# Start of an attention and FFN kernel: where tiles are centred, how x is loaded, dummies, orders and banks

## The edit

Tiles 1, 2 and 3 are centred on GpSimd and not on VectorE (tile 0 stays), with the means in SBUF and no longer in PSUM. x comes in transfers of tiles 0 and 1, and of 2 and 3; before it was tile 0, and the other three. There are 8 dummies of 512 columns ahead of the first transpose (7 before), and 17 of 256 columns in four places after it (9 before). ScalarE's square root waits for the statistics and not for the centred tiles. The four instruction lists, the order of the weights' transfers, BANK, BEFORE and PROJECTED are new. No arithmetic on the data is added or left out. The diff, cut:

```diff
-WARM_UPS = 7
-
-
-X_LOADS = [(0,), (1, 2, 3)]
+WARM_UPS = 8
+
+
+X_LOADS = [(0, 1), (2, 3)]
...
+        moments = sbuf("moments", [TILES, 2])
...
-        moments = aside[:, 0:2 * TILES].rearrange("p (t a) -> p t a", a=2)
-        rough, quotient, deviation = (aside[:, (i + 2) * TILES:(i + 3) * TILES] for i in range(3))
+        rough, quotient, deviation = (aside[:, i * TILES:(i + 1) * TILES] for i in range(3))
...
             load_x(0)
-            load_x(1)
+            load_x(2)
             load_first(0)
             load_first(1)
             load_rope()
...
             load_w(W_Q)
             load_w(W_Q + 1)
             load_w(W_Q + 2)
+            load_w(W_Q + 3)
             load_w(W_O)
-            load_w(W_Q + 3)
+            load_w(W_O + 2)
+            load_w(W_O + 1)
+            load_t(GATE)
+            load_t(UP)
             load_t(DOWN)
-            load_w(W_O + 1)
-            load_w(W_O + 2)
-            load_t(UP)
             load_w(W_O + 3)
-            load_t(GATE)
...
             pe.wait_ge(warm_set, 1)
             warm_up(WARM_UPS)
             turn_x(0)
+            warm_up(3, 256)
+            turn_x(1)
             warm_up(4, 256)
-            turn_x(1)
+            turn_x(2)
+            warm_up(6, 256)
+            by_high("k0", HIGH[0:1])
             warm_up(2, 256)
-            by_high("k0", HIGH[0:1])
-            warm_up(1, 256)
-            turn_x(2)
+            turn_x(3)
             warm_up(2, 256)
+            by_high("k1", HIGH[0:2])
             by_high("k0", HIGH[1:2])
-            turn_x(3)
             by_high("k0", HIGH[2:])
-            by_high("k1", HIGH[0:2])
+            by_high("k2", HIGH[0:2])
+            by_low("k0")
+            by_high("k2", HIGH[2:])
             by_high("k1", HIGH[2:])
-            by_low("k0")
+            by_high("k3", HIGH[0:2])
             by_low("k1")
-            by_high("k2", HIGH[0:2])
-            by_high("k2", HIGH[2:])
-            by_high("k3", HIGH[0:2])
+            by_low("k2")
             by_high("k3", HIGH[2:])
+            by_high("v2")
+            by_low("k3")
+            by_high("v1")
+            by_low("v2")
+            by_low("v1")
             by_high("v0")
-            by_low("k2")
-            by_high("v2")
             by_low("v0")
...
-            by_high("q2")
+            turn_k()
             sum_state(0)
-            by_low("q2")
-            turn_k()
             sum_state(1)
             turn_q(0)
             by_high("q3")
+            score(0)
             by_low("q3")
             turn_q(1)
-            score(0)
             from_state(0)
+            turn_q(2)
+            from_own(0)
             score(1)
+            score(2)
             from_state(1)
-            from_own(0)
-            turn_q(2)
             from_own(1)
+            total(UP)
+            from_state(2)
             turn_o(0)
-            from_state(2)
             turn_q(3)
-            score(2)
-            total(UP)
+            from_own(2)
             turn_o(1)
             score(3)
-            from_own(2)
             from_state(3)
             from_own(3)
             total(GATE)
+            add_y(0)
             turn_o(2)
-            add_y(0)
+            up(0)
+            turn_o(3)
             total(DOWN)
             add_y(1)
-            up(0)
             up(1)
             gate(0)
-            turn_o(3)
             gate(1)
             turn_hidden(0)
             add_y(2)
...
             statistics(0)
             centre(0)
             statistics(1)
-            centre(1)
             statistics(2)
-            centre(2)
             statistics(3)
-            centre(3)
             input_lo(0)
             input_lo(1)
+            input_lo(2)
             deviations()
-            input_lo(2)
             input_lo(3)
             rotate(0)
             add_sine(0)
             rotate(1)
...
             def roots():
-                for t in range(TILES):
-                    act.wait_ge(centred[t], 1)
+                act.wait_ge(moments_done, TILES)
                 s.activation(root, moments[:, :, 1], ACT.Sqrt, bias=eps, scale=0.25).then_inc(root_done, 1)
 
             def quarters():
-                for t in range(TILES):
-                    act.wait_ge(centred[t], 1)
+                act.wait_ge(moments_done, TILES)
                 act.wait_ge(constants_set, 2)
                 s.activation(quarter, moments[:, :, 1], ACT.Identity, bias=neg_eps, scale=-0.25).then_inc(quarter_done, 1)
 
...
+            def centre(t):
+                pool.wait_ge(moments_done, t + 1)
+                p.tensor_scalar(xc[:, t], x_in[:, t], moments[:, t, 0:1], -1.0, ALU.subtract, ALU.mult
+                                ).then_inc(centred[t], 1)
...
+            centre(1)
+            centre(2)
+            centre(3)
             split_first_lo(0)
             split_first_lo(1)
             negate_sine()
             scale_rope(0)
             scale_rope(1)
             scale_rope(2)
+            split_lo(W_V)
+            scale_rope(3)
+            split_lo(W_Q)
+            split_lo(W_Q + 1)
+            split_lo(W_Q + 2)
+            set_ones()
             halve()
-            split_lo(W_V)
-            split_lo(W_Q)
-            scale_rope(3)
-            split_lo(W_Q + 1)
-            set_ones()
-            split_lo(W_Q + 2)
+            split_lo(W_O)
             split_lo(W_Q + 3)
-            split_lo(W_O)
             split_lo(W_O + 1)
             round_t(UP)
             round_t(GATE)
```

More of the change, by code:

```diff
@@ L36 @@
 BANK = {
[5 rows of a table removed]
[5 rows of a table added]
 }
 BEFORE = {
[7 rows of a table removed]
[7 rows of a table added]
 }
-PROJECTED = ["k0", "k1", "k2", "v0", "v1", "k3", "v2", "v3", "q0", "q1", "q2", "q3"]
+PROJECTED = ["k0", "k1", "k2", "k3", "v2", "v1", "v0", "q0", "v3", "q2", "q1", "q3"]
 TURNED = ["K", "Q0", "Q1", "Q2", "O0", "Q3", "O1", "O2", "O3", "H0", "H1"]
@@ L432, in _ @@
             turn_x(0)
+            warm_up(3, 256)
+            turn_x(1)
             warm_up(4, 256)
-            turn_x(1)
+            turn_x(2)
+            warm_up(6, 256)
+            by_high("k0", HIGH[0:1])
             warm_up(2, 256)
-            by_high("k0", HIGH[0:1])
-            warm_up(1, 256)
-            turn_x(2)
+            turn_x(3)
             warm_up(2, 256)
+            by_high("k1", HIGH[0:2])
             by_high("k0", HIGH[1:2])
-            turn_x(3)
             by_high("k0", HIGH[2:])
-            by_high("k1", HIGH[0:2])
+            by_high("k2", HIGH[0:2])
+            by_low("k0")
+            by_high("k2", HIGH[2:])
             by_high("k1", HIGH[2:])
-            by_low("k0")
+            by_high("k3", HIGH[0:2])
             by_low("k1")
-            by_high("k2", HIGH[0:2])
-            by_high("k2", HIGH[2:])
-            by_high("k3", HIGH[0:2])
+            by_low("k2")
             by_high("k3", HIGH[2:])
+            by_high("v2")
[3 more added lines that the diff above has]
+            by_low("v1")
             by_high("v0")
-            by_low("k2")
-            by_high("v2")
             by_low("v0")
[L455 to L458, removed]
+            by_high("q0")
+            by_high("q1")
+            by_low("q0")
             by_high("v3")
             by_low("v3")
-            by_high("q0")
-            by_low("q0")
-            by_high("q1")
+            by_high("q2")
+            by_low("q2")
             by_low("q1")
-            by_high("q2")
+            turn_k()
             sum_state(0)
-            by_low("q2")
-            turn_k()
             sum_state(1)
@@ L640, in _ @@
             rotate(1)
+            add_sine(1)
             feature(0)
-            add_sine(1)
             rotate(2)
@@ L649, in _ @@
             rotate(4)
+            feature(3)
             add_sine(4)
-            feature(3)
             rotate(5)
@@ L655, in _ @@
             rotate(6)
+            add_sine(6)
             feature(5)
-            add_sine(6)
+            mask_scores(0)
+            feature(6)
             rotate(7)
-            mask_scores(0)
             add_sine(7)
+            normalise(0)
             mask_scores(1)
-            feature(6)
-            normalise(0)
+            mask_scores(2)
             feature(7)
+            rescale(UP)
             normalise(1)
-            mask_scores(2)
+            normalise(2)
+            mask_scores(3)
             output_lo(0)
-            rescale(UP)
-            mask_scores(3)
-            normalise(2)
+            output_lo(1)
             rescale(GATE)
-            output_lo(1)
+            normalise(3)
             rescale(DOWN)
             output_lo(2)
-            normalise(3)
             hidden_up(0)
@@ L774, in _ @@
             input_hi(1)
+            roots()
             split_first(1)
             input_hi(2)
-            roots()
+            input_hi(3)
             quarters()
-            input_hi(3)
             load_functions()
@@ L784, in _ @@
             split_w(W_Q + 1)
```

(26 more changed lines are left out.)

## The program it belongs to

```python
xn = layernorm(x)                                   # x: 2 x 512 x 256
q, k, v = xn @ Wq.T, xn @ Wk.T, xn @ Wv.T           # 16, 4 and 4 heads of 128
q, k = rope(q), rope(k)
qf, kf = elu(q) + 1, elu(k) + 1
state, z = cumsum(kf (x) v), cumsum(kf)             # causal linear attention
attn = (qf . state) / (qf . z + 1e-6) @ Wo.T
scale = mean(abs(w)) + 1e-8                          # for each w of up, gate, down
w = clip(round(w / scale), -1, 1) * scale
ffn = (silu(xn @ w_up.T) * (xn @ w_gate.T)) @ w_down.T
out = x + attn + ffn
```

## Baseline

| | us |
|---|---|
| median of 2 runs | 64.75 (64.15 and 65.36) |
| profiled execution, time | 64.44 |
| its span, first to last instruction, slowest core | 62.6 |
| spans of cores 0 to 7 | 61.6, 61.6, 62.6, 62.0, 61.2, 62.5, 62.1, 61.7 |
| mean granted TensorE clock of cores 0 to 7 | 0.945, 0.951, 0.921, 0.946, 0.954, 0.927, 0.927, 0.954 |
| PE busy, by the page | 56.5 (91%) |
| VectorE, ScalarE, GpSimd busy | 41.7, 45.4, 33.3 |

### One profiled run, no edit

One profiled execution on the slowest core, in us unless ns is written; L12 is line 12 of the kernel. 1 busy time (PEld: TensorE's weight loads), 2 busy tenths in 40 slices (PEclk: granted clock), 3 DMA queues, 4 the chain that ended last, 5 costly groups with the idle time before them and its releaser, 6 DMA issues.

```text
span 62.0 us, 976 instructions; the slowest of 8 cores (61.2 to 62.6 us)
## 1 busy us (share of the span) xinstructions
PE 56.5 (91%) x322; PEld 46.7 (75%) x322; DVE 41.7 (67%) x93; ACT 45.4 (73%) x65; POOL 33.3 (54%) x30
## 2 busy tenths in 40 slices
PE   0998399999999999999999999999999999999920
PEld 0334278888788888899986699966999978899910
DVE  3060996589999957899938886919943917990420
ACT  4402455998996899898457997989979999599000
POOL 5100098749999992590000699300939999960000
PEclk9999999999988888888888999999999999999999
DMA  0498999999999899999940000000000000000002
GB/s 0 108 279 189 244 278 330 296 314 306 362 359 354 240 296 428 388 224 351 396 190 0 0 5 0 0 0 0 11 0 0 0 0 0 0 0 0 0 0 85
DMA packets 2596, 9.36 MB, mean 151 GB/s; under 512 B 288, under 2 KB 544, under 8 KB 2208
## 3 DMA queue, kind: packets, MB, share of 16 engines
q1 hardware_dynamic: 2592, 9.31, 47.5%
HBM read 9.18 MB, written 0.13 MB: 150 GB/s over the span
## 4 chain that ended last, share of the span: by engine, by line
PE 84%; DMA 8%; DVE 2%; SPq 1%; issue 0%; DVEq 0%
PE bank L311 30%; PE bank L398 9%; PE bank L348 8%; DMA x_in<-x 8%; PE bank L407 6%; PE bank L372 6%; PE bank L379 6%; PE bank L386 6%; PE bank L341 5%; PE bank L426 3%; PE bank L297 2%; PE bank L256 2%; DVE stats L519 1%; DVE xc L525 1%; DVE x_in L685 1%; SPq L217 1%
## 5 line engine op out<-in xcount | busy, mean ns | idle before, releaser
L864 POOL TENSOR_TENSOR w_split<-w_raw,w_split 128x1024 fp32r<-128x1024 f32 x9 | 21.4, 2390 | 9.4 <-ACT w_split L721 9.4
L311 PE MATMUL bank<-w_split,xt 128*128 128x512 f32 x72 | 19.9, 432 | 0.0
L311 PEld LDWEIGHTS bank<-w_split,xt 128*128 128x128 f32 x72 | 14.9, 212 | 3.0 <-DVE feat L556 0.2
L721 ACT ACTIVATE w_split<-w_raw 128x1024 fp32r<-128x1024 f32 x9 | 9.3, 1050 | 0.0
L870 POOL TENSOR_SCALAR t_raw<-t_raw,inverse 128x2048 f32<-128x2048 f32 x3 | 6.0, 1984 | 5.2 <-DVE inverse L580 5.2
L555 DVE TENSOR_TENSOR bank<-bank,rope_all 128x512 f32<-128x512 f32 x8 | 5.6, 697 | 3.0 <-PE bank L311 2.6
L256 PE MATMUL bank<-kt 128*128 128x256 bf16 (+1 forms) x16 | 5.9, 511 | 1.5 <-DVE kt L511 1.5
L398 PE MATMUL bank<-w_split 128*128 128x256 f32 x48 | 6.7, 289 | 0.0
L398 PEld LDWEIGHTS bank<-w_split 128*128 128x128 f32 x48 | 6.0, 190 | 0.0
L741 ACT ACTIVATE tern<-t_raw,neg_round 128x2048 fp32r<-128x2048 f32 x3 | 5.9, 1996 | 0.0
L348 PE MATMUL bank<-ident,feat 128*128 128x128 f32 x36 | 5.8, 287 | 0.0
(11 more groups left out here) (72 smaller groups left out, 88.0 us busy)
## 6 DMA issues: line engine op xcount, KB each, us to landing
w_raw<-w_attn SPq DMA_DIRECT2D x9, 512.0 KB, 11.6
t_raw<-w_ffn SPq DMA_DIRECT2D x3, 1024.0 KB, 20.6
w_raw<-w_attn SPq DMA_DIRECT2D x2, 256.0 KB, 5.4
x_in<-x SPq DMA_DIRECT2D x1, 384.0 KB, 4.8
rope_all<-rope SPq DMA_DIRECT2D x1, 258.0 KB, 6.1
x_in<-x SPq DMA_DIRECT2D x1, 128.0 KB, 2.3
out<-x_in SPq DMA_DIRECT2D x1, 128.0 KB, 1.7
```

Of the source, the lines that this page charges most:

```text
L311: mm = nc.tensor.matmul(ps(name), xt[:, s, half, columns(t)], weights(low, i, half), start=(s, low, half) == HIGH[0], stop=(s, low, half) ...
L721: s.activation(w_split[:, 0, slot(i)], w_raw[:, i], ACT.Copy).then_inc(w_hi[i], 1)
L864: p.tensor_tensor(w_split[:, 1, slot(i)], w_raw[:, i], raw(w_split[:, 0, slot(i)]), ALU.subtract).then_inc(w_lo[i], 1)
```

## A guess before measuring

TensorE alone was taken to bound the kernel from 10.26 us, so gains had to come earlier: 64.75 us less 0.4 for the transposes' place and 0.4 for the clock gave about 64.0 us, between 62.9 and 65.4.

## On the chip

The edit cost 2.1% of the run time.

The changed kernel took 66.01 us (median of 11 runs, 64.63 to 67.78), the kernel before 65.07 us (10 runs, 64.15 to 66.42). The ratio of the changed kernel to the one before is 1.0214, with a 95% interval of 1.0139 to 1.0288: slower, clear of the noise, though the interval doesn't settle whether by more than 2%. The ratio is made of undisturbed runs alone, so it is not the quotient of the two medians, which is 1.014. The profiled execution of the changed kernel took 66.27 us. Its 17 dummies of 256 columns stand in five places (3, 4, 6, 2 and 2), not in four.

What follows compares the result with a forecast made beforehand.

Steps and rivals of the forecast that it cites:

- Statistics end 1.3 us earlier, and GpSimd was idle there: First 10 us: taking three centrings of 0.42 us off VectorE ends the statistics about 1.3 us earlier; GpSimd has room.
- Tile 0 comes 0.8 us later, and the weights hide that: Start of the kernel: tile 0's doubled transfer lands an estimated 0.8 us later, hidden behind the wait for the weights.
- the forecast of an earlier start: First 10 us: earlier statistics, and transposes three and four ahead of most first products, were to gain 0.4 us.
- More dummies make the dip rarer, worth 0.4 us: Ahead of the dip: eight more dummies close TensorE's idle time, so the clock falls less often; counted at 0.4 us.
- the dip: Core 2's granted clock of 0.50 around 11 to 12 us, where core 3 had 1.00; at most 1.7 us.
- The prediction's own case for the other side: 17 dummies at low clock delay the first product 1 us, a new-order stall adds half a microsecond: 66.1 us.
- New orders can only add stalls behind 10 us: From 10.26 us TensorE runs back to back with all work kept, so new orders and banks can't gain there.

## Afterwards

### Why the prediction was wrong

It forecast 64.0 us, a gain, with a range up to 65.4. The kernel takes 66.01 us, and 1.0214 times what it took before. The step that failed is the one on the dummies, which counted them as a gain of 0.4 us and their own time on TensorE's path at nothing; beside it, the time of GpSimd's centring had no term.

**The main cause.** The dummies added behind the third transpose run at half rate on just the cores that are late already, and the slowest core is the time. On such a core fourteen dummies lay on the chain of waits with 2.93 us, and the unbroken run of products began at 13.3 us, where before it began at 10.94 us at the latest. A core before that was at half rate too began at 10.74 us with 1.10 us of dummies on its chain; of the 2.6 us between the two cores 1.83 are dummies and 1.14 the later second transpose, less a product of 0.43. With eight of the dummies taken out the kernel took 62.78 us against 63.44 before on the same chip, ratio 0.987 (0.979 to 0.995), and of the 1.3 us by which cores with a recorded fall of the clock are slower than before, 0.85 were gone. Leaving out cores at a clock of about 0.86, not one of 84 core spans was then 61.5 us or more; of the changed kernel's 14 of 78 were, and of the kernel's before 16 of 170 (with the centring moved back as well, it was 3 of 32). Half of what the dummies give is taken back on such a core: its products began 1.26 us earlier, but its first ones then ran at half rate, and the core ended 0.6 us earlier. The centring on GpSimd is the second cause: 1.14 us a tile where VectorE takes 0.42. Moved back, it took 0.58 us off cores with no recorded fall of the clock and nothing off the others; whole kernel 63.39 us against 63.44, ratio 0.988 (0.975 to 1.002). With either edit alone the kernel is not slower than before, so the shares don't add up. Which of the two is the larger cause is less firm. The two ratios don't differ by more than their intervals, both are from a chip on which the changed kernel was not run, and in the mean over cores the two give back about the same (the centring 0.18 of 0.76 us on one chip, the dummies 0.22 of 0.51 on another). And the edit that moved the centring back left the means in SBUF, where a centring on VectorE took 1.53 us beside GpSimd on a late core. That the dummies come first rests on the slow cores.

**Statistics end 1.3 us earlier, and GpSimd was idle there.** VectorE was indeed relieved: the last statistics ended at 6.20 to 8.16 us, before at 7.30 to 9.19, in the mean 1.4 us earlier. But GpSimd's own time was never priced. Being idle is not being fast: its chain of three took 3.39 us, the last tile was centred 0.6 us later in the mean (8.63 to 10.60 us, before 7.75 to 9.64), and TensorE waited up to 0.97 us for GpSimd ahead of the second transpose. This step failed too.

**Tile 0 comes 0.8 us later, and the weights hide that.** Its statistics began at 3.49 to 5.45 us in place of 3.12 to 3.60, 0.9 us later in the mean, so the estimate was good for the mean core and not for the one that sets the time. On the four cores where the delay was over a microsecond nothing hid it: TensorE stood idle for 0.58 to 1.60 us ahead of the first transpose, and worked at 1.2 GHz soon behind that. The weights' arrival stood on the chain of waits of one core only; on the seven others it was x, VectorE and GpSimd. On the four cores in time the forecast of an earlier start came true: products began at 9.57 to 10.24 us, against 9.92 to 10.94. It brought no shorter span at a like clock: 61.3 and 62.1 us at 0.954, before 61.2 and 61.7.

**More dummies make the dip rarer, worth 0.4 us.** This is the step that failed, as said above. By the records the dip was rarer: a mean clock of 0.96 to 0.985 had 9 of the 46 spans from 0.96 up, against 20 of 56 before on the same chip. But the records miss some falls. The size of the term came from comparing core 2 before with core 3, as a core without the dip; core 3's dummies took 0.21 to 0.24 us for 256 columns from 7.96 to 9.90 us, which is half rate, so the comparison doesn't price the dip. The longest wait, up to 1.60 us, lies ahead of all the added dummies but one; and a dummy in a fixed list is work on the path wherever nothing else is waited for. The prediction's own case for the other side (the dummies at the low clock hold the first product back by 1 us, 66.1 us in all) was what happened in its main part, and slower by over 2% was given a chance of 0.12 only. Its 1 us was not worked out: eight dummies more at 0.23 us, as in its own row, are 1.8, and 1.83 were measured. It wanted a stall in the new order as well; what came instead was the late x and the slow centring. That 66.1 lies beside 66.01 is luck.

**New orders can only add stalls behind 10 us.** This was not settled. From the end of the long run of products to the last matmul core 1 had 32.91 us before and 32.98 after, with two products fewer left to do, which are 0.43 us; but its mean clock was 0.951 before and 0.984 after, so the two are not alike. Cores with no recorded fall took 59.38 us with VectorE centring and eight dummies fewer against 59.42 before on the same chip, which leaves little for the new order. No run has isolated it: the kernel with loads, centring and head as before took 65.18 us against 63.44, but its loss lay in the first 14 us, where my edit had put VectorE and GpSimd in each other's way, and on its slowest core a half of the K weights came late.

**The two transfers of x.** Put back alone, with centring on GpSimd, the old transfers did not help: 65.29 us against 63.44 before, ratio 1.029 (1.023 to 1.036). The idle time moved from the first transpose to the second, up to 2.63 us. So the late landing starts the loss on the slow cores, but the old split is not its cure.

### What to carry to other kernels

Price an operation on the engine that it moves to by its own operation and shape, even where that engine is idle. Price a filler at the low rate as well, at its place in the list: 256 columns took 0.213 us where the clock had fallen and 0.11 elsewhere, and they stood on the path just where TensorE was late. In a kernel on eight cores look at the core where the transfer lands last: here the four late cores took 63.8 to 64.3 us and the four in time 60.2 to 62.1, and the time is the slowest core's.

### What the runs showed of the hardware

- GpSimd's tensor_scalar with subtract and multiply took 1.14 us for 128x256; the one with multiply and add took 0.40 us for the same shape, and 0.43 us for 128x192 with a scalar per partition. The Trainium skill ("GPSIMD Engine Reference", section "3.1 Elementwise — side-by-side cycle accounting") has about 2.6 cycles per element, and puts that down to the two inputs of tensor_tensor. From this I work out an estimate of 0.55 us for 256 elements at the page's 1.2 GHz; neither form of tensor_scalar took that, so the measurements, 1.14 and 0.40 us, decide. Why the two forms differ was not tested.
- VectorE's centring of 128x256, with its means in SBUF, took 1.48 us in place of 0.42 while GpSimd's subtraction ran from 7.91 to 9.18 us. The two ended 0.3 us apart. The Trainium skill ("SBUF — State Buffer", section "SBUF: two separate sides") calls the shared port pair an exclusive lock, which a VectorE operation with two SBUF inputs and a GpSimd operation take in turn; the trace agrees.
- With a transfer of 256 KB ahead of all others the first statistics began between 3.49 and 5.45 us on the eight cores of one execution, with one of 128 KB between 3.12 and 3.60. A half of the K weights landed at 12.20 us on one core of another execution.
- The records of the granted clock can read 1.00 while matmuls go at 1.2 GHz, 0.43 us for 512 columns.
